# Cross attention with keys masked per head in SBUF in place of a DRAM round trip, value halves copied by ScalarE, and new engine orders

**Trace summary.** How to read it: one execution, slowest core, us unless ns; L and a number is a source line. 1 busy time by engine, 2 the same in 40 slices (tenths; PEclk the granted TensorE clock), 3 DMA queues, 4 the chain that set the end, 5 groups by cost and what they waited for, 6 DMA issues and landing times.

```text
span 1313.5 us, 53289 instructions
## 1 busy us (share of the span) xinstructions
PE 1155.9 (88%) x19811; PEld 1001.2 (76%) x19811; DVE 954.3 (73%) x2511; ACT 1000.9 (76%) x3149; POOL 997.8 (76%) x1678
## 2 busy tenths in 40 slices
PE   0569899999999999999999999999999999999986
PEld 0457788787788878787887878887787878887875
DVE  2446787778777877877787777778778777877772
ACT  1247788888888878788888887888888878888864
POOL 1246788888888888887888888788888888887874
PEclk9978999999999999999999999999999999999999
DMA  6322333333333333334333433333333333334321
GB/s 173 108 82 80 127 120 103 126 124 110 105 129 124 99 121 124 110 109 131 124 108 107 129 122 99 124 124 103 112 125 124 103 122 124 110 108 133 125 78 36
DMA packets 137337, 149.07 MB, mean 113 GB/s; under 512 B 14342, under 2 KB 119707, under 8 KB 137179
## 3 DMA queue, kind: packets, MB, share of 16 engines
q1 hardware_dynamic: 137306, 148.66, 35.6%
HBM read 40.11 MB, written 24.61 MB: 49 GB/s over the span
## 4 chain that ended last, share of the span: by engine, by line
DMA 36%; DVE 24%; PE 21%; SPq 11%; issue 6%; ACT 1%; POOL 1%; DVEq 0%; POOLq 0%; ACTq 0%
DMA qk_dram<-qk_parts 22%; DMA qk_stack<-qk_dram 11%; DVE ra L819 10%; DVE rb L819 10%; SPq L448 5%; SPq L440 5%; PE psum L990 5%; PE psum L1136 3%; PE psum L997 2%; PE psum L983 2%; DVE den L930 2%; PE psum L1017 1%; DMA maskT<-in 1%; PE psum L985 1%; PE psum L984 1%
## 5 line engine op out<-in xcount | busy, mean ns | idle before, releaser
L990 PE MATMUL psum<-xnT,wqkv 128*128 128x128 f32 x2048 | 252.0, 277 | 0.3 <-ACT memT L595 0.3
L990 PEld LDWEIGHTS psum<-xnT,wqkv 128*128 128x128 f32 x2048 | 241.1, 194 | 0.8 <-ACT memT L595 0.5
L516 POOL TENSOR_TENSOR probs_near<-probs,rden 128x256 f32<-128x256 f32 x256 | 158.5, 619 | 93.0 <-DVE rden L937 92.2
L824 DVE TENSOR_TENSOR z<-psum,wT 77x512 f32<-77x512 f32 x256 | 163.7, 679 | 46.6 <-PE psum L997 46.5
L506 POOL TENSOR_TENSOR qT<-ra,rs 128x512 f32<-128x512 f32 x128 | 163.4, 1276 | 34.9 <-DMA rs<-rb 34.9
L819 DVE TENSOR_TENSOR ra<-psum,rope 128x512 f32<-128x512 f32 x256 | 173.4, 677 | 15.0 <-PE psum L990 9.9
L819 DVE TENSOR_TENSOR rb<-psum,rope 128x512 f32<-128x512 f32 x256 | 173.9, 679 | 0.0
L508 POOL TENSOR_TENSOR kall<-ra,rs 128x512 f32<-128x512 f32 x128 | 163.0, 1274 | 5.2 <-DMA rs<-rb 5.2
L512 POOL TENSOR_SCALAR z<-z 77x512 f32<-77x512 f32 x256 | 151.0, 615 | 20.3 <-DVE z L824 19.8
L666 ACT ACTIVATE z<-z 77x512 f32<-77x512 f32 x256 | 148.6, 633 | 15.7 <-POOL z L512 15.5
L829 DVE TENSOR_REDUCE less_max<-psum 128x4 f32<-128x324 f32 x128 | 57.4, 490 | 141.7 <-PE psum L1012 141.7
(11 more groups left out here) (142 smaller groups left out, 3013.4 us busy)
## 6 DMA issues: line engine op xcount, KB each, us to landing
rs<-rb SPq DMA_DIRECT2D x256, 256.0 KB, 2.4
qk_dram<-qk_parts SPq DMA_DIRECT2D x64, 307.5 KB
qk_stack<-qk_dram SPq DMA_DIRECT2D x256, 76.9 KB
vals_far<-vals SPq DMA_DIRECT2D x128, 128.0 KB, 2.4
seq_in<-in SPq DMA_DIRECT2D x64, 166.5 KB
out<-out_sb SPq DMA_DIRECT2D x64, 64.0 KB, 1.8
maskT<-in SPq DMA_DIRECT2D x64, 38.5 KB
ctx_all<-in SPq DMA_DIRECT2D x5, 320.0 KB, 5.6
```

What stands on the lines that cost most here:

```text
L516: nc.gpsimd.tensor_tensor(probs_near[:, slots, :], probs[:, slots, 0:SEG], scale.broadcast_to([S, 4, SEG]), ALU.mult)
L824: return V.tensor_tensor(z0[:, 4 * t:4 * t + 4, :], at(f"xs{t}")[0:S2, :].rearrange("k (h q) -> k h q", h=4), wT[:].unsqueeze(1).broadcast ...
L990: last = mm(at(name)[:, S * n:S * (n + 1)], wqkv[:, lo + 128 * n:lo + 128 * (n + 1)], xnT[:], start=n == 0)
```

**Timings so far.**

- time, median of 3 runs: 1323.95 us (1317.02 to 1329.44)
- profiled execution, its own time: 1315.27 us
- its span in the profile: 1313.5 us
- busy: TensorE (PE) / weight loads (PEld): 1155.9 us (88%) / 1001.2 us (76%)
- busy: VectorE (DVE) / ScalarE (ACT) / GpSimd (POOL): 954.3 us (73%) / 1000.9 us (76%) / 997.8 us (76%)
- chain that ended last, by engine: DMA 36%, DVE 24%, PE 21%, SyncE's queue (SPq) 11%, issue 6%
- its largest lines: qk_dram<-qk_parts 22%, qk_stack<-qk_dram 11%, DVE ra and rb (rotary) 10% each
- granted TensorE clock: 0.987 of full speed
- transpose of the cross context, first and last of 64: starts at 42.3 and 1266.1 us

**Reference program.**

```python
# layer 0: cross attention to 77 context tokens, 16 heads of 8
q, k, v = x @ Wq + bq, ctx @ Wk + bk, ctx @ Wv + bv          # per head: 128x8, 77x8, 77x8
scores = q @ k.T / sqrt(8)
scores = clip(0.5 * scores * mask + 0.5 * scores, -50, 50)
x = layer_norm(x + softmax(scores) @ v @ Wo + bo) * gamma + beta

# layer 1: self attention, 16 heads of 64, causal inside segments of 64, with
# 16 persistent keys and 16 equal memory keys (pooled context) in front
q, k, v = split(rms_norm(x) @ to_qkv_w); q, k = rope(q), rope(k)
x = x + softmax(where(mask, q @ kf.T / 8, -1e30)) @ vf @ to_out_w
a, g = split(rms_norm(x) @ ff_w1 + ff_b1)
x = x + (silu(g) * a) @ ff_w2 + ff_b2
```

**Patch.** The DRAM round trip of the cross scores is gone. Queries get their bias on VectorE (`qb`), and keys are written four times (`kz`), each time multiplied by a 0/1 column (`own_rows`) that keeps one head of four in each quarter of the rows; a cross score is then a plain fp32 matmul over 32 rows. The weights of these projections are no longer interleaved on the host. VectorE, not ScalarE, copies the cross values `v0`. The mask is packed with the sequence into one load. ScalarE copies the values across the halves from PSUM (`values_across`), with the value weights reordered on the host, and the DMA of `vals_far` is gone. Both kernels subtract two of the four maxima on TensorE. The pipeline is one stage shorter (`LEAD` 5), and the banks and the program orders of all engines are new; of these the orders of TensorE and ScalarE in a turn are shown after the diff.

```diff
-MEANS, POOLED, TOKENS_A, TOKENS_B = 3, 5, 2, 4
-LEAD = 6
+MEANS, POOLED, TOKENS_A, TOKENS_B = 0, 0, 6, 1
+LEAD = 5
...
-        cols = sb("cols", [128, 6 + 2 * FCH])
+        cols = sb("cols", [128, 6 + 2 * FCH + GROUP])
+        own_rows = cols[:, 6 + 2 * FCH:]
...
-        seq_in = sb("seq_in", [128, S + S2 + D])
-        maskT = sb("maskT", [S2, S])
+        seq_in = sb("seq_in", [128, S + S2 + D + S])
+        maskT = seq_in[0:S2, S + S2 + D:]
-        qk_parts = sb("qk_parts", [D, 3, S + S2 + 1], F32R)
-        qk_stack = sb("qk_stack", [128, GROUP, S + S2 + 1], F32R)
+        qb = sb("qb", [D, S])
+        kz = sb("kz", [D, GROUP, S2])
...
 # SyncE
-                    sp.dma_start(qk_dram.rearrange("t p s -> p t s"), qk_parts[:, :, 0:S + S2].bitcast(F32)).then_inc(parts_out, 16)
-                    sp.wait_ge(parts_out, done[6] * 16)
-                    for r in range(GROUP):
-                        sp.dma_start(qk_stack[32 * r:32 * r + 3 * HD0, :, 0:S + S2].bitcast(F32),
-                                     qk_dram.rearrange("t (d r g) s -> r (t d) g s", r=GROUP, g=GROUP)[r]).then_inc(stacks_in, 16)
...
-                    for p in range(2):
-                        sp.dma_start(vals_far[SEG * p:SEG * (p + 1), :, :],
-                                     vals[SEG * (1 - p):SEG * (2 - p), :].rearrange("k (a p e) -> k a p e", p=2, e=2 * DH)[:, :, p, :]).then_inc(vals_far_in, 16)
...
-                    sp.dma_start(maskT[:], mask_t[bass.ds(seq[6], 1), :, :].rearrange("b k s -> (b k) s")).then_inc(inputs_in, 16)
...
 # ScalarE
+            def values_across(p):
+                return copy(vals_far[SEG * p:SEG * (p + 1), :, :].rearrange("k c e -> k (c e)"), at(f"v{p}")[SEG * (1 - p):SEG * (2 - p), :])
...
-                    copy(v0[:, :, 0:HD0], at("qkv")[0:S2, 256:384].rearrange("k (h d) -> k h d", h=H)).then_inc(v0_kept, 1)
-                    nc.scalar.activation(qk_parts[:, 0:2, S:S + S2], at("qkv")[:, S:S + S2].unsqueeze(1).broadcast_to([128, 2, S2]), ACT.Identity,
-                                         bias=cols[:, BK:BK + 1])
-                    nc.scalar.activation(qk_parts[:, 0::2, 0:S], at("qkv")[:, 0:S].unsqueeze(1).broadcast_to([128, 2, S]), ACT.Identity,
-                                         bias=cols[:, BQ:BQ + 1])
...
 # VectorE
-                    V.scalar_tensor_tensor(out=qk_parts[:, 1, 0:S], in0=at("qkv")[:, 0:S], scalar=cols[:, BQ:BQ + 1],
-                                           in1=qk_parts[:, 0, 0:S].bitcast(F32), op0=ALU.add, op1=ALU.subtract)
-                    V.scalar_tensor_tensor(out=qk_parts[:, 2, S:S + S2], in0=at("qkv")[:, S:S + S2], scalar=cols[:, BK:BK + 1],
-                                           in1=qk_parts[:, 0, S:S + S2].bitcast(F32), op0=ALU.add, op1=ALU.subtract).then_inc(k_rest_ready, 1)
...
+            def keys_of_heads():
+                return V.scalar_tensor_tensor(out=kz[:], in0=at("qkv")[:, S:S + S2].unsqueeze(1).broadcast_to([D, GROUP, S2]),
+                                              scalar=cols[:, BK:BK + 1], in1=own_rows.unsqueeze(2).broadcast_to([D, GROUP, S2]),
+                                              op0=ALU.add, op1=ALU.mult)
...
+                    dve.wait_ge(qkv_filled, done[6])
+                    V.tensor_copy(v0[:, :, 0:HD0], at("qkv")[0:S2, 256:384].rearrange("k (h d) -> k h d", h=H))
+                    keys_of_heads()
...
+                    V.tensor_scalar(qb[:], at("qkv")[:, 0:S], cols[:, BQ:BQ + 1], None, ALU.add).then_inc(qb_ready, 1)
...
 # TensorE
             def cross_scores():
-                for g in range(GROUP):
+                for n in range(GROUP):
                     for r in range(GROUP):
-                        part = slice(32 * r, 32 * r + 3 * HD0)
-                        last = mm(at(f"xs{r}")[0:S2, S * g:S * (g + 1)], qk_stack[part, g, S:S + S2], qk_stack[part, g, 0:S])
+                        rows = slice(32 * r, 32 * (r + 1))
+                        last = mm(at(f"xs{r}")[0:S2, S * n:S * (n + 1)], kz[rows, n, :], qb[rows, :])
```

More of the change, by code:

```diff
@@ L300, in build @@
         z2_clamped = sem("z2_clamped")
+        z2_exp = sem("z2_exp")
         z2_masked = sem("z2_masked")
         z3_clamped = sem("z3_clamped")
-        z3_exp = sem("z3_exp")
         z3_masked = sem("z3_masked")
         tasks = (
+            ("k1", 0, 3, (k1_rotated,)),
+            ("q1", 5, 3, (q1_rotated,)),
+            ("turned0", 6, 2, (probsT0_ready,)),
+            ("turned3", 4, 2, (probsT3_ready,)),
+            ("lin", 1, 1, (sT_ready,)),
             ("turned2", 2, 2, (probsT2_ready,)),
[L308 to L311, removed]
+            ("u", 3, 4, (u_kept,)),
+            ("scores1", 7, 3, (probs1_exp,)),
+            ("o0", 5, 2, (oT0_ready,)),
@@ L324, in build @@
[L324 to L339, removed]
+            ("o3", 6, 2, (oT3_ready,)),
+            ("pv", 3, 4, (c0_ready,)),
+            ("scores0", 0, 3, (probs0_exp,)),
+            ("c0T", 5, 4, (c0T_ready,)),
+            ("qkv", 2, 5, (qb_ready,)),
+            ("wo", 1, 4, (y_ready,)),
+            ("out", 5, 2, (x1_ready,)),
+            ("scores2", 7, 3, (probs2_exp,)),
@@ new lines, in build @@
+            ("scores3", 0, 3, (probs3_exp,)),
+            ("xs0", 3, 5, (z0_masked,)),
+            ("xs1", 6, 5, (z1_masked,)),
+            ("xs2", 2, 5, (z2_masked,)),
+            ("xs3", 4, 5, (z3_masked,)),
+            ("v1", 1, 3, (vals_far1_ready,)),
+            ("v0", 4, 3, (vals0_ready,)),
+            ("xnT", 5, 4, (xnT_ready,)),
+            ("turned1", 3, 3, (probsT1_ready,)),
+            ("k0", 5, 4, (k0_rotated,)),
+            ("hnT", 2, 2, (hnT_ready,)),
+            ("q0", 7, 4, (q0_rotated,)),
@@ L340, in build @@
+            ("down", 3, 1, (out_ready,)),
+            ("gate", 2, 2, (gate_ready,)),
         )
@@ L426, in store_memory_values @@
                 sp.wait_ge(setup_act, 4)
-                sp.dma_start(memv_dram, memv[:]).then_inc(memv_stored, 16)
-                sp.wait_ge(memv_stored, 16)
+                for p in range(2):
+                    sp.dma_start(memv_dram.rearrange("b (c p e) -> b p c e", p=2, e=2 * DH)[:, p, :, :],
+                                 memv[:, BANK * p:BANK * (p + 1)].rearrange("b (c e) -> b c e", e=2 * DH)).then_inc(memv_stored, 16)
+                sp.wait_ge(memv_stored, 32)
             def body(n, seq, done):
[L431 to L435, removed]
-                if seq[3] is not None:
-                    sp.wait_ge(k1_rotated, done[4])
+                if seq[3] is not None:
+                    if first(seq[3]):
+                        other_weights()
+                    sp.wait_ge(q0_rotated, done[4])
+                    passed(sp, sp_passed)
+                    for odd in range(2):
+                        sp.dma_start(rs[odd::2, half(0)], rb[1 - odd::2, half(0)]).then_inc(swapped0_in, 16)
+                if seq[5] is not None:
+                    if first(seq[4]):
+                        context_loads(2, 3)
+                        first_weights()
+                    wait(sp, xb_ready, done[5])
+                    passed(sp, sp_passed)
+                    sp.dma_start(seq_in[:], seq_pack[bass.ds(seq[5], 1), :, :].rearrange("b p n -> (b p) n")).then_inc(inputs_in, 16)
+                    if first(seq[5]):
+                        context_loads(0, 1)
+                if seq[3] is not None:
+                    sp.wait_ge(q1_rotated, done[4])
                     passed(sp, sp_passed)
@@ L459, in body @@
                 if seq[3] is not None:
-                    sp.wait_ge(vals0_ready, done[4])
+                    if first(seq[3]):
+                        store_memory_values()
+                    wait(sp, heads_filled, done[3])
                     passed(sp, sp_passed)
-                    for p in range(2):
-                        sp.dma_start(vals_far[SEG * p:SEG * (p + 1), :, :],
-                                     vals[SEG * (1 - p):SEG * (2 - p), :].rearrange("k (a p e) -> k a p e", p=2, e=2 * DH)[:, :, p, :]).then_inc(vals_far_in, 16)
[L465 to L469, removed]
-                    sp.dma_start(maskT[:], mask_t[bass.ds(seq[6], 1), :, :].rearrange("b k s -> (b k) s")).then_inc(inputs_in, 16)
[L471 to L477, removed]
+                    sp.dma_start(vals_pre[0::BAND, :, :].rearrange("n (f h) d -> n f (h d)", f=2),
+                                 memv_dram[bass.ds(seq[3], 1), :].rearrange("b (f n e) -> (b n) f e", f=2, n=4)).then_inc(memv_in, 16)
             pipeline(sp, body)
@@ L519, in body @@
             def body(n, seq, done):
[L520 to L532, removed]
+                if seq[2] is not None:
+                    pool.wait_ge(rden3_set, done[3])
+                    normalised(3).then_inc(probs3_ready, 1)
+                    pool.wait_ge(rden2_set, done[3])
+                    normalised(2).then_inc(probs2_ready, 1)
                 if seq[1] is not None:
@@ L539, in body @@
                 if seq[3] is not None:
```

(195 more changed lines are left out.)

286 lines of the change are left out of this document (88 added, 198 removed).

**After the run.** New time over old: 0.9664, so faster.

| | before | after |
|---|---|---|
| median time | 1325.33 us (1317.02 to 1329.44) | 1280.42 us (1276.92 to 1281.40) |
| ratio, with 95% interval | | 0.9664 [0.9613, 0.9715] |
| span of the profiled execution | 1313.5 us | 1279.6 us |
| TensorE busy / idle in the span | 1155.9 / 157.6 us | 1190.9 / 88.7 us |
| cross context's transpose, first and last of 64 | 42.3 and 1266.1 us | 27.8 and 1227.4 us |

The account below looks back on a forecast made before the run. TensorE, busy 88% of the span, and one loop through DMA were taken to set the pace. 1324 - 102 (idle) + 41 (cross scores) = 1263 us; 22 us of new waits gave 1285 us, range 1235 to 1338.

Parts of the forecast that it names:

- Idle that can go: TensorE's waits for the stacked query and key parts (78.1 us) and first input and mask loads (24.4 us): at most 102.5 us.
- Longer cross scores: On TensorE, 16 cross scores a sequence become plain fp32, two matmuls each in the profile: an estimated 41 us added.
- ScalarE: two copies of values against three instructions lost: ScalarE gains two value copies of about 0.61 us, loses 0.39 + 0.47 us of query and key parts and a 0.27 us copy.
- VectorE, an estimated 0.4 us more a sequence: VectorE's work was estimated to grow by 0.4 us a sequence.
- New waits: With all orders new, part of the freed idle returns as waits between engines: 0.35 us a sequence, 22 us in all.
- The path named for a slower outcome: ScalarE's late gate delays GpSimd and self scores, costing TensorE 1.3 us a sequence: 1346 us; slower by over 1% had chance 0.22.

**Why the prediction came out near the time, and where its steps were wrong.**

The forecast was 1285 us, faster, and the time was 1280.4 us against 1325.3 us, ratio 0.966. The main cause of the gain is that the round trip of queries and keys through DRAM is gone, and it pays mainly once, while the pipeline fills. Of 33.9 us between the two traced spans, 24.1 us were won before the eighth of 64 sequences and 15.3 us in the next 50 turns; 5.5 us were lost at the end, where the granted clock was 0.94 in that execution. In a second trace of the same kernel, on another chip, it was 0.98, and the end took 161.0 us, as in the old kernel (160.6 and 161.2 us in two traces).

With the masked keys alone put into the old kernel, the eighth sequence came at 181.75 us, where the old kernel had 199.15 us and 197.62 us on two chips and the changed one 175.04 us: about two thirds or more of the shorter fill come from that one part. The first round trip had stood in SyncE's program order ahead of the next sequence and the large weights, whose load was issued at 25.72 us, and at 9.77 us without it. In time the masked keys alone gave only 0.6% (1292.5 us against 1300.4 us on the same chip): at 18.87 us a turn the old orders had another limit, by its trace the mask load behind the value copies in SyncE's queue.

Point by point:

- *Idle that can go, 102.5 us* (78.1 us of waiting for the stacks, 24.4 us for the mask). Both waits did go. But 33.0 us of them lay before the eighth sequence, 14.1 us and 11.6 us of that in two single waits; these are no gain of a turn. In the next 50 turns they came to 62.2 us, of which longer work on TensorE (22.5 us) and the new wait for ScalarE (30.9 us) took most back. And the steady part of the stack wait belonged to the chip as much as to the kernel: on another chip the unchanged old kernel waited 62.5 us, ran at 18.69 us a turn instead of 19.07, and took 1297 us instead of 1325 us, while the changed kernel took 1279 us. There the change gained only 1.3%.
- *Longer cross scores, +41 us*. Measured +40.4 us of TensorE busy time (73.1 against 32.7 us). The estimate from another group of small fp32 matmuls that run four at a time was right. The Trainium skill says in "FP8 and Floating Point Precision", TensorE Precision Notes, that true fp32 takes four passes through the array; the trace shows two records for each such matmul and 2.24 times the busy time of the float32r form, so a fourfold cost is not what was measured here. But it was not a cost of the kernel: with the scores in float32r again the time was 1277.8 us, hardly less.
- *ScalarE: two copies of values against three instructions lost, "that is level"*. This step failed. As a sum of busy time it was nearly true (1000.9 us before, 1020.1 us after). But the copies stand where, in the trace, ScalarE works for 9.56 us without a gap in a loop of 18.76 us, and TensorE waits at its end: 37.5 us in all. Left out, the copies brought the kernel to 1245.2 us and 18.22 us a turn; done by DMA as before, to 1249.9 us and 18.31 us. They cost about 30 us, nearly as much as the net gain between the traced spans.
- *VectorE, an estimated 0.4 us more a sequence*. It was 34.6 us, 0.54 us a sequence; no row stood behind the estimate, and the sum did not use it.
- *New waits, 22 us*. The size was a guess that came out too low. TensorE's idle time fell by 68.9 us where 102.5 us of waits went, so 33.6 us came back, and the wait for ScalarE before the weighing is 37.5 us by itself (other, smaller waits went). The path named for a slower outcome began with ScalarE's value copies, as the real one does, but led on through the gate and GpSimd to the self scores; there TensorE waited for GpSimd once, for 0.9 us. The wait that came stands before the weighing.

That the number came near is in part luck. Between the traced spans the misses partly cancel: TensorE's work grew by 35.0 us and not 41, and 33.6 us of idle came back and not 22, so that 33.9 us were gained where the sum has 39. The gain between the medians is 11 us larger, 44.9 us, mostly because the traced execution of the old kernel was 10 us shorter than its median; the forecast did not treat that spread.

By the share of its weight loads (82%; its matmuls 93%) TensorE would be the engine to relieve first; so says "Perfetto Trace Analysis" in the Trainium skill under Identifying the Most-Contended Engine. Here that did not hold: 0.54 us less TensorE work a turn moved the pace by 0.03 us, and 1.2 us less ScalarE work (80% busy) moved it by 0.55 us. The search for the gap and for what releases it, which the same page gives under Optimization Strategy, leads to the right place: the wait before the weighing.

What stays open: how the rest of the shorter fill, some 6 to 7 us, and the better pace against the old orders with masked keys (18.77 us against 18.87 us a turn) divide between the shorter pipeline, the packed mask load and the new orders. That was not tried. The granted clock up to the eighth sequence was 0.93 in the old kernel, 0.95 in the changed one and 0.96 with the masked keys alone; by an estimate from the first two (7% of 199 us less 5% of 175 us) about 5 us of the 24.1 us, at most, came by way of the clock. Why it fell at the end in one execution of the changed kernel and less in the other is open too.

**What to carry to other kernels.**

In a software pipeline split the trace into fill, turns and drain before you sum waits: a wait that occurs 62 times may hold a fifth of its time in one. Moving a copy from DMA to an engine with spare busy time costs nothing only if that engine has idle time between the event it waits for and the one that waits for it; add up the loop, not the engine. The loop through a DRAM round trip made the time differ by 2% between chips here, so compare such a kernel on more than one.

**What the runs showed of the hardware.**

A ScalarE copy from PSUM of 64 partitions took as long as one of 128: 0.59 to 0.60 us for 64x512 and 0.58 to 0.60 us for 128x512 elements. The same store of 307 KB to DRAM took 4.5 to 4.7 us in the turns shown on one chip and 4.1 to 4.5 us on another, while VectorE's rotary products took 677 to 680 ns on both; the kernel that waits for it differed by 2% between the chips, the one without it by 0.2%. With no DMA in the loop that sets the pace, the turns of the changed kernel repeated within 0.03 us (18.76 to 18.79 us, from the sixth turn nearly to the last), where those of the old one ranged from 18.6 to 19.5 us, with one of 20.7 us in which the granted clock was 0.50 for 3.4 us. Two executions of the changed kernel differed in their last 13%: at a granted clock of 0.94 the same 2425 matmuls kept TensorE busy 146.75 us, at 0.98 141.03 us.
